# Probabilities-times-values products in pairs, and expert outputs returned by gathers inside the next attention

## The chip, the cores and the metric

One core of a Trainium2 chip runs the whole kernel in one launch. The metric is device time in microseconds; the profiled execution is one run, shown by its span and by its time from start to end. The engines are TensorE (PE), VectorE (DVE), ScalarE (ACT), GpSimd (POOL) and SyncE (SP); each runs its own list of instructions in order, and they meet at semaphores. DMAs are issued from SP's and POOL's lists.

## The reference

The input is 16 sequences of 256 tokens of width 128. Four sublayers follow, each of the form `x = x + layernorm(f(layernorm(x)))`:

```python
x = x + _layernorm(attention_0(_layernorm(x)))      # 16 heads of width 8, projection W_o
x = x + _layernorm(experts_top1(_layernorm(x)))     # 8 experts 128 -> 512 -> 128
x = x + _layernorm(attention_1(_layernorm(x)))      # the same heads, causal, no projection
x = x + _layernorm(two_experts_plus_shared(_layernorm(x)))

def experts_top1(x):
    probs = softmax(x @ router_W + router_b)
    e = argmax(probs)
    return probs[e] * (relu(x @ W1[e] + b1[e]) @ W2[e] + b2[e])
```

`_layernorm(x)` is `(x - mean) / sqrt(var + 1e-5)`, without weights.

## The kernel before

**Attention.** Both attentions work batch by batch in a software pipeline written out by hand: in iteration i (from -4 to 16) batch i+4 is normalised ("prepare"), i+3 projected, i+2 and i+1 get their row maxima, i is attended, i-1 finished. An iteration has 16 slots in the first attention and 12 in the causal one. In each slot TensorE does transposed scores of the attended batch (`scores_T`, L1589, and a mask matmul L1586 when causal), whatever else is due in the slot, and scores of a later batch (`scores`, L1569, mask L1566). VectorE takes the row maxima of the scores (L1173), ScalarE the exponentials of the transposed scores (L972). Scores have two PSUM banks, transposed scores three. The maxima of a batch are split into three bfloat16 parts on POOL (`split_max`, L788 to L794), transposed on PE (L1530) and sent by SP as extra rows of the stacked queries (L621); `scores_T` of slot 0 waits for them.

The product with the values is done by `p_v(b, m)` (L1604) for each quarter of the heads and each half of the keys, m = 0 to 7: four heads at once on 32-column tiles, float32, eight passes. `pv_slot` says in which slot each of the eight groups stands: slots 3, 5, 7, ... 17 in the first attention (17 is slot 1 of the next iteration), 3, 4, 6, 7, 9, 10, 12, 13 in the second. The two halves of the keys (even m, odd m) add up in one PSUM region.

GpSimd's work in an iteration is, in this order: the low parts of Q and K (`split_low`), `split_max`, `pre_norm` of the prepared batch (L763, L764, L768; PE transposes its result, L1539, in slot 0 of the next iteration) and `post_norm` of the finished batch (L801 to L810).

**Experts.** Tokens are sorted by expert into 39 tiles of 128. For each tile SP copies the expert's packed weights (578 KB) within SBUF into a ring of four (L670), when the tile four before has left it; POOL gathers the tokens (`gather`, L846); PE transposes them (L1696), and multiplies by both weights (L1704, L1713), two, one and no tiles ahead; VectorE adds the bias into a ring of four output tiles `s_y` (L1398). POOL then scatters each output tile to token order in DRAM (`give_back`, L853), with `gather` of a later tile and `give_back` in turn. SP waits for all scatters and loads the result in eight blocks of four tiles (512 tokens). ScalarE multiplies each by its gate (`gate_results`, L1061), VectorE takes mean and variance and normalises (`route_post_stats`, `route_post_moments`, `route_post_norm`), POOL takes the power and adds to x (`route_post`, `route_add`). Block 0 is done ahead of iteration -4 of the second attention, the rest within it, by the table

```python
RESULTS_IN = {-3: (1,), -2: (2, 3), -1: (4, 5), 0: (6, 7)}
```

Block k holds batches 2k and 2k+1, so the block must be added before batch 2k is prepared in iteration 2k-4. The last sublayer (800 to 971 us) runs over the blocks.

Of the kernel before, what the change touches and what calls it, by code (L numbers as in the profile page):

```python
# [11 lines left out]
P = 128  # L12
D = 128
# [90 lines left out]
class RoutedSignals:  # L104


    def __init__(self, sem):
# [32 lines left out]
        self.gated = sem("r_gated")  # L140
# [9 lines left out]
        self.w_in = [sem(f"r_w_in{i}") for i in range(PACK_RING)]  # L150
        self.returned = [sem(f"r_returned{i}") for i in range(PACK_RING)]
        self.loaded = [sem(f"r_loaded{k}") for k in range(BLOCKS)]
# [75 lines left out]
class Attention:  # L228
# [3 lines left out]
    def __init__(self, causal, done, units_done):  # L232
# [16 lines left out]
        self.pv_slot = [u + 2 for u in lasts]  # L249
# [28 lines left out]
def sandwich_kernel(nc, x_in, w_qkv0, w_o, b_o, r_w, r_b, fw1, fb1, fw2, fb2, w_qkv1, b_qkv1,  # L278
                    gate_w, ew1, eb1, ew2, eb2, sw1, sb1, sw2, sb2, out):
    with ExitStack() as ctx:  # L280
# [72 lines left out]
        gate = sb("gate", [P, TILES])[:]  # L353
# [10 lines left out]
        places_i = y[:].rearrange("p a t d -> p (a t d)")[:, D:D + SLOT_TILES].bitcast(mybir.dt.int32)  # L364
        numbers_i = y[:].rearrange("p a t d -> p (a t d)")[:, 2 * D:2 * D + 2 * TILES].bitcast(mybir.dt.int32)\
            .rearrange("p (s t) -> p s t", s=2)
        places = sb("places", [P, SLOT_TILES])
# [17 lines left out]
        owner = sb("owner", [P, SLOT_TILES], mybir.dt.uint32)  # L385
# [20 lines left out]
        unowned = carve(sorting, SLOT_TILES)  # L406
# [30 lines left out]
        results = carve(routed_results, TILES, D)  # L437
# [18 lines left out]
        routed_y = nc.dram_tensor("routed_y", [(TILES + SLOT_TILES) * P, D], FP32, kind="Internal").ap()  # L456
# [25 lines left out]
        RESULTS_IN = {-3: (1,), -2: (2, 3), -1: (4, 5), 0: (6, 7)}  # L482
# [75 lines left out]
        def run_attention(eng, a, iteration, before=lambda i: None):  # L558
# [3 lines left out]
            for i in range(-4, 2):  # L562
                before(i)
                iteration(*attention_schedule(a, i, i), i)
# [11 lines left out]
        def _(sp):  # L576
# [40 lines left out]
            def attention(a):  # L617
# [29 lines left out]
                def iteration(prepare, project, find_max, fold_max, attend, finish, i=None):  # L647
# [24 lines left out]

            for k in range(2, BLOCKS):
                store(k)
# [10 lines left out]
            for ring in range(PACK_RING):  # L685
                sp.wait_ge(rt.returned[ring], 16 * len(range(ring, SLOT_TILES, PACK_RING)))
            for k in range(BLOCKS):
                sp.dma_start(results[:, k * TPK:(k + 1) * TPK, :],
                             routed_y[k * BLOCK:(k + 1) * BLOCK, :].rearrange("(t p) d -> p t d", p=P)).then_inc(rt.loaded[k], 16)
# [23 lines left out]
        def _(pool):  # L713
# [8 lines left out]
            pool.iota(places_i, pattern=[[P, SLOT_TILES]], base=TILES * P + 1, channel_multiplier=1).then_inc(consts_pool, 1)  # L722
            pool.iota(ids_i[:], pattern=[[1, P]], base=0, channel_multiplier=0).then_inc(consts_pool, 1)
            pool.iota(rank_i[:], pattern=[[-1, EXPERTS]], base=EXPERTS, channel_multiplier=0).then_inc(consts_pool, 1)
            pool.wait_ge(consts_pool, 11)
# [11 lines left out]
            pool.tensor_copy(places[:], places_i).then_inc(consts_pool, 1)  # L737
# [10 lines left out]
            def route_post(k):  # L748
                pool.wait_ge(rt.post_ve, 2 * (k + 1))
                power(r_rstd[:, TPK * k:TPK * (k + 1)], r_ve[:, TPK * k:TPK * (k + 1)]).then_inc(rt.post_pow, 1)  # L750

            def route_add(k):
                block = bass.ds(k * TPK, TPK)
                pool.wait_ge(rt.post_norm, TPK * (k + 1))
                pool.tensor_tensor(x[:, block, :], x[:, block, :], results[:, block, :], ALU.add).then_inc(rt.x_out, TPK // TPB)

            def attention(a, before=lambda i: None):
# [54 lines left out]
                def iteration(prepare, project, find_max, fold_max, attend, finish, i=None):  # L812
                    results_in = RESULTS_IN.get(i, ()) if a.causal else ()
# [6 lines left out]
                    for k in results_in[:1]:  # L820
                        route_post(k)
# [4 lines left out]
                    for k in results_in[1:]:  # L826
                        route_post(k)
                    for k in results_in[:1]:
                        route_add(k)
# [4 lines left out]
                    for k in results_in[1:]:  # L834
                        route_add(k)
# [986 lines left out]
```

## Time and profile before

| | us |
|---|---|
| median of 3 runs (967.49 to 968.11) | 967.83 |
| the profiled execution | 972.87 |
| its span, first to last instruction | 971.1 |
| PE busy | 846.1 |
| DVE busy | 555.9 |
| ACT busy | 471.8 |
| POOL busy | 451.5 |

The busy times are sums over the whole span, and the stages have different limits. In the span the first attention reaches to about 320 us, routing and sorting to 360, the expert tiles to 462, the second attention to about 800 and the last sublayer to the end. Times inside the trace are measured from the start of the span.

### The profile page before, as it was taken

The page shows a single profiled execution, that of the slowest core. Times are in us where ns is not written, and L with a number is a line of the kernel's source. Part 1 is how long each engine was busy: PE and PEld are TensorE (multiplying, and loading weights), DVE is VectorE, ACT ScalarE, POOL GpSimd, SP SyncE. Part 2 cuts the span into 40 slices and gives each one's busy share as a digit, 9 for nine tenths or more (in the row PEclk, how much of TensorE's full clock was granted, in tenths as well). Part 3 has the DMA queues.
Part 4 walks back from the last instruction along what each step waited for, and adds up shares of the span by engine and source line. Part 5 has one row for each costly group of instructions (what it writes and reads, how often), then busy time and mean ns, then how long its engine had stood idle before and what let it go on. Part 6 is the DMA issues. An engine that isn't in the chain of part 4 may idle for free.

```text
span 971.1 us, 21673 instructions
## 1 busy us (share of the span) xinstructions
PE 846.1 (87%) x7074; PEld 561.3 (58%) x7074; DVE 555.9 (57%) x1631; ACT 471.8 (49%) x958; POOL 451.5 (46%) x646
## 2 busy tenths in 40 slices
PE   3799999999999319888158999999999999999995
PEld 2365555555556218778134566666666567777774
DVE  2778888888894363333268867676766432233321
ACT  2166767777665103333213555556555644444441
POOL 5334545455333127776355645454543343334440
PEclk8599999999997559999657999999999999999998
DMA  3454545452301027776642332323232000000000
GB/s 101 135 142 121 146 114 149 109 152 88 115 25 56 11 103 252 288 280 234 171 128 69 92 109 86 115 83 114 84 113 71 3 1 11 12 11 11 11 11 22
DMA packets 70857, 95.96 MB, mean 99 GB/s; under 512 B 8067, under 2 KB 58531, under 8 KB 66179
## 3 DMA queue, kind: packets, MB, share of 16 engines
q1 hardware_dynamic: 68291, 89.95, 30.0%
q0 software_dynamic: 2496, 5.12, 2.0%
q8 instruction: 39, 0.64, 0.3%
q14 instruction: 31, 0.25, 0.1%
HBM read 51.74 MB, written 19.33 MB: 73 GB/s over the span
## 4 chain that ended last, share of the span: by engine, by line
PE 70%; DVE 10%; POOL 8%; issue 6%; DMA 5%; ACT 1%; SPq 1%; POOLq 0%; DVEq 0%; ACTq 0%
PE banks L1604 12%; PE banks L1589 10%; PE banks L1569 10%; PE banks L1779 8%; PE banks L1770 7%; PE banks L1586 4%; PE banks L1546 3%; PE banks L1566 3%; PE banks L1614 3%; DVE nmax L1173 2%; POOL routed_y L853 2%; POOL work L846 2%; DMA work<-routed_x,token 2%; DMA q_stack<-qk_dram 2%; PE banks L1704 1%
## 5 line engine op out<-in xcount | busy, mean ns | idle before, releaser
L1173 DVE TENSOR_REDUCE nmax<-banks 128x2 f32<-128x512 f32 (+1 forms) x448 | 299.8, 686 | 122.7 <-PE banks L1569 119.6
L972 ACT ACTIVATE stage<-banks 128x512 f32<-128x512 f32 x448 | 261.6, 598 | 169.9 <-PE banks L1589 167.7
L1569 PE MATMUL banks<-k_stack,q_stack 72*128 72x256 bf16 (+1 forms) x1024 | 181.2, 271 | 11.5 <-DMA q_stack<-qk_dram 6.2
L1589 PE MATMUL banks<-q_stack,k_stack 75*128 75x256 bf16 (+1 forms) x1024 | 174.8, 264 | 0.0
L1604 PE MATMUL banks<-stage,v 128*32 128x256 f32 (+1 forms) x2048 | 152.4, 370 | 0.1
L1589 PEld LDWEIGHTS banks<-q_stack,k_stack 75*128 75x128 bf16 x1024 | 86.0, 99 | 65.8 <-ACT stage L972 35.0
L1569 PEld LDWEIGHTS banks<-k_stack,q_stack 72*128 72x128 bf16 x1024 | 92.1, 101 | 52.0 <-DVE nmax L1173 23.4
L1779 PEld LDWEIGHTS banks<-late 128*128 128x128 f32 x768 | 98.9, 192 | 38.2 <-issue 38.2
L775 POOL TENSOR_TENSOR work<-work 128x512 f32<-128x512 f32 x32 | 37.1, 1158 | 157.1 <-DVE work L1165 157.1
L1080 ACT ACTIVATE late<-banks,late 128x512 f32<-128x512 f32 x96 | 66.0, 687 | 83.0 <-PE banks L1770 83.0
L1779 PE MATMUL banks<-late 128*128 128x128 f32 x768 | 99.8, 275 | 0.0
L1770 PE MATMUL banks<-late 128*128 128x512 f32 x192 | 95.9, 595 | 0.0
L1566 PE MATMUL banks<-mask_q,ident_bf 128*128 128x256 bf16 (+1 forms) x192 | 62.5, 326 | 8.4 <-DVE nmax L1173 7.1
L1604 PEld LDWEIGHTS banks<-stage,v 128*32 128x32 f32 x2048 | 40.7, 108 | 50.5 <-issue 33.0
L1586 PE MATMUL banks<-mask_k,ident_bf 128*128 128x256 bf16 (+1 forms) x192 | 61.1, 318 | 2.0 <-DMA q_stack<-mT 1.9
L1445 DVE TENSOR_TENSOR late<-banks,late 128x512 f32<-128x512 f32 x8 | 5.5, 692 | 89.7 <-PE banks L1779 89.7
L1392 DVE TENSOR_SCALAR work<-banks,late 128x128 f32<-128x128 f32 x78 | 23.8, 348 | 54.7 <-PE banks L1704 53.6
L801 POOL TENSOR_TENSOR post_rstd<-post_ve,neg_half 128x2 f32<-128x2 f32 x32 | 22.6, 708 | 65.4 <-DVE post_nmean L1221 65.4
L979 ACT ACTIVATE work<-banks 128x512 f32<-128x512 f32 x64 | 38.2, 597 | 23.0 <-PE banks L1604 21.5
L900 POOL TENSOR_TENSOR late<-late,neg_half 128x4 f32<-128x4 f32 x8 | 8.1, 1018 | 87.2 <-DVE late L1455 87.2
L846 POOL DMA_INDIRECT work<-routed_x,token x39 | 37.9, 973 | 20.4 <-issue 11.3
L1539 PE MATMUL banks<-ident,xn 128*128 128x128 f32 x64 | 14.5, 314 | 37.0 <-POOL xn L768 37.0
(199 smaller groups left out, 1297.1 us busy)
## 6 DMA issues: line engine op xcount, KB each, us to landing
late<-late SPq DMA_DIRECT2D x39, 578.0 KB, 3.5
k_stack<-qk_dram SPq DMA_DIRECT2D x96, 192.0 KB
q_stack<-qk_dram SPq DMA_DIRECT2D x96, 192.0 KB
qk_dram<-work SPq DMA_DIRECT2D x64, 192.0 KB, 2.3
late<-L_ffn_W SPq DMA_DIRECT2D x16, 256.0 KB, 6.0
late<-routed_y SPq DMA_DIRECT2D x8, 256.0 KB, 4.7
out<-x SPq DMA_DIRECT2D x7, 256.0 KB, 2.3
x<-L_attn_x SPq DMA_DIRECT2D x3, 512.0 KB, 8.0
```

The costliest lines, as they stand in the source:

```text
L846: pool.indirect_dma_start(s_x[:, ring, :], None, routed_x, bass.IndirectOffsetOnAxis(token[:, s:s + 1], 0))\
L972: act.activation(probs[:, m % RING, j:j + heads, q0:SEQ], ps_st[:, a.bank(b, u, T_BANKS), 0:heads * (SEQ - q0)].rearrange("p (h q) -> p h ...
L979: act.activation(oT[:, half], ps_o, ACT.Copy).then_inc(sig.o_sb, 1)
L1080: act.activation(f_h[:, u % 4, :], hidden_bank(u), ACT.Relu, bias=mb1[:, u // FC, u % FC:u % FC + 1])\
L1173: dve.tensor_reduce(nmax[:, b.pair, qt, h:h + heads], ps_s[:, a.bank(b, u, S_BANKS), :].rearrange("p (h k) -> p h k", h=heads), AX.X, ALU.max,
L1566: pe.matmul(bank[:, :, keys - P:keys], ident_bf[:], mask_q[:].unsqueeze(1).to_broadcast([P, heads, P]), start=True, stop=False, skip_group ...
L1569: last = pe.matmul(bank[:, h, :], q_stack[0:STACK, b.ring, h0 + h, qt * P:(qt + 1) * P], k_stack[0:STACK, b.ring, h0 + h, 0:keys], start=n ...
L1586: pe.matmul(bank[:, :, 0:P], ident_bf[:], mask_k[:].unsqueeze(1).to_broadcast([P, heads, P]), start=True, stop=False, skip_group_check=True)
L1589: last = pe.matmul(bank[:, h, :], k_stack[0:SHIFT + PARTS, b.ring, h0 + h, kt * P:(kt + 1) * P], q_stack[0:SHIFT + PARTS, b.ring, h0 + h, ...
L1604: last = pe.matmul(ps_o[VW * j:VW * (j + 1), quarter % 2, q0:SEQ], v[:, b.ring, kt, quarter * HPQ + j, :], probs[:, m % RING, j, q0:SEQ], ...
L1770: pe.matmul(hidden_bank(u), mw1[:, m, c * P:(c + 1) * P], f_xT[:, pair, m, :], start=True, stop=True)\
L1779: last = pe.matmul(y_bank(pair)[:, t, :], f_h[:, u % 4, t * P:(t + 1) * P], mw2[:, m, c, :], start=u == 0 and t == 0, stop=u == UNITS - 1, ...
```

## The change

1. Both halves of the keys of a quarter of heads are multiplied in the same slot, one group right behind the other: `pv_slot` becomes 5, 5, 9, 9, 13, 13, 17, 17 and 4, 4, 7, 7, 10, 10, 13, 13.
2. Output tiles of the experts are written by SP, in sorted order, with a plain DMA (`keep`) behind the weight load that waits for the same tile. POOL's `give_back` is gone; all 39 gathers of tokens stand in a row, each waiting only for its ring buffer.
3. When all are written, POOL gathers the outputs of a block back to token order with four indirect DMAs (`take_back`), into one of two buffers `back`: blocks 0 and 1 ahead of the second attention, block 2 in iteration -2, block 3 in 0, and 4 to 7 in iterations 2, 4, 6, 8. The block is normalised and added one iteration later (-3, -1, 1, 3, ...; block 0 ahead of -4, as before). SP's eight loads are gone.
4. ScalarE's multiplication by the gate is gone. A layernorm of gate times y equals one of y with 1e-5 divided by the squared gate, so VectorE keeps 1e-5 times the squared sum of exponentials (`gate_eps`) and adds it to the variance.
5. The tables that the scatter needed (`places`, `unowned`, `owner`) go, `slot_of` comes.

```diff
-        self.pv_slot = [u + 2 for u in lasts]
+        self.pv_slot = [lasts[m + 1 - m % 2] + 2 for m in range(PVS)]
...
-        results = carve(routed_results, TILES, D)
+        back = carve(routed_results, 2, TPK, D)
...
-        RESULTS_IN = {-3: (1,), -2: (2, 3), -1: (4, 5), 0: (6, 7)}
+        RESULTS_IN = {-3: (1, 1), -1: (2, 0), 1: (3, 1)}
+        RETURNS = {-2: (2, 0), 0: (3, 1)}
...
                 for j in range(RING):
-                    iteration(*attention_schedule(a, turn * RING + (2 + j), 2 + j))
+                    results_of = (turn * (RING // 2) + (4 + j // 2), j // 2) if a.causal and j % 2 else None
+                    returns_of = (turn * (RING // 2) + (4 + j // 2), j // 2) if a.causal and j % 2 == 0 else None
+                    iteration(*attention_schedule(a, turn * RING + (2 + j), 2 + j), None, results_of, returns_of)
...
+            def keep(s, n):
+
+                sp.dma_start(sorted_y[bass.ds(n * P, P), :], s_y[:, s.ring, :]).then_inc(rt.returned[s.ring], 16)
+
...
                 for j in range(PACK_RING):
-                    load(sorted_tile(turn, j, PACK_RING))
+                    s = sorted_tile(turn, j, PACK_RING)
+                    load(s)
+                    keep(s, turn * PACK_RING + j)
...
                     if fold_max:
                         split_max(fold_max)
...
-                    for k in results_in[:1]:
-                        route_add(k)
+                    if result is not None:
+                        route_add(*result)
+                    if returned is not None:
+                        take_back(*returned)
                     if prepare:
                         pre_norm(prepare)
                     if finish:
                         post_norm(finish)
...
-            def give_back(s):
-
-                ring = s % PACK_RING
-                pool.wait_ge(rt.y_sb, s + 1)
-                pool.indirect_dma_start(routed_y, bass.IndirectOffsetOnAxis(owner[:, s:s + 1], 0), s_y[:, ring, :], None)\
-                    .then_inc(rt.returned[ring], 16)
+            def take_back(k, pair):
+
+                if isinstance(k, int):
+                    slots = slot_of[:, k * TPK:(k + 1) * TPK]
+                else:
+                    slots = slot_now[:]
+                    pool.tensor_copy(slots, slot_of[:, bass.ds(k * TPK, TPK)]).then_inc(rt.slots_copied, 1)
+                    wait_alone(pool, rt.slots_copied, k - 3, consts)
+                for t in range(TPK):
+                    pool.indirect_dma_start(back[:, pair, t, :], None, sorted_y,
+                                            bass.IndirectOffsetOnAxis(slots[:, t:t + 1], 0))\
+                        .then_inc(rt.loaded[k] if isinstance(k, int) else rt.loaded_rest, 16)
...
+                pool.wait_ge(rt.owners, 1)
+                for s in range(SLOT_TILES):
+                    gather(s)
                 pool.wait_ge(rt.owners, 2)
-
-                for s in range(PACK_RING):
-                    gather(s)
-                for s in range(SLOT_TILES + 1):
-                    if s + PACK_RING < SLOT_TILES:
-                        gather(s + PACK_RING)
-                    if s >= 1:
-                        give_back(s - 1)
+                for ring in range(PACK_RING):
+                    pool.wait_ge(rt.returned[ring], 16 * len(range(ring, SLOT_TILES, PACK_RING)))
+                take_back(0, 0)
+                take_back(1, 1)
...
-                dve.tensor_scalar(r_ve[:, block], r_mv[:, pair, :, 1], EPS, None, ALU.add).then_inc(ready, 1)
+                if gated:
+                    dve.tensor_tensor(r_ve[:, block], r_mv[:, pair, :, 1], gate_eps[:, block], ALU.add).then_inc(ready, 1)
...
-            RESULT_SLOTS = ({2: route_post_stats, 3: route_post_moments, 6: route_post_norm},
-                            {4: route_post_stats, 5: route_post_moments, 9: route_post_norm})
+            RESULT_SLOTS = {2: route_post_stats, 3: route_post_moments, 6: route_post_norm}
```

## Rows read from the trace of the kernel before

**Rows 1.** both attentions' stretches: us, busy us per engine, granted clock, DMA share
```profile
140.00:275.00 135.00, 133.88 (x1265) 77.46 (x1264) 110.67 (x287) 94.76 (x195) 63.82 (x108) 1.00 0.39 113
...
560.00:770.00 210.00, 208.06 (x2216) 130.84 (x2214) 140.81 (x376) 123.10 (x231) 99.46 (x170) 1.00 0.29 89
```

**Rows 2.** timeline of PE, first attention: start, us, instruction, count
```profile
149.50 0.38 PE L1569 MATMUL banks<-k_stack,q_stack 72*128 72x256 bf16 x2
149.81 0.64 PE L1604 MATMUL banks<-stage,v 128*32 128x256 f32 x8
150.38 0.39 PE L1589 MATMUL banks<-q_stack,k_stack 75*128 75x256 bf16 x2
```

**Rows 3.** chain in order of time, expert stage; start us, us, what
```profile
369.07 4.35 DMA late<-late
...
384.68 0.99 POOL routed_y L853
385.97 0.97 POOL work L846
```

**Rows 4.** timeline of PE, the first expert tiles
```profile
370.35 0.27 PE L1696 MATMUL banks<-ident,work 128*128 128x128 f32 x1
...
372.25 0.27 PE L1696 MATMUL banks<-ident,work 128*128 128x128 f32 x1
373.66 1.02 PE L1704 MATMUL banks<-work,late 128*128 128x128 f32 x7 [1.14 <-DMA late<-late]
```

**Rows 5.** chain in order of time, hand-over and ramp of the second attention
```profile
462.42 2.27 DMA routed_y<-stage,owner
...
507.55 1.71 PE banks L1546 x4
...
544.88 0.92 PE banks L1546 x4
```

**Rows 6.** timeline of DVE after the experts; [idle before <-releaser]
```profile
469.06 0.87 DVE L1110 BATCH_NORM_STATS2 r_st<-late 128x6 f32<-128x128 f32 x4 [7.20 <-ACT late L1061]
...
471.85 1.12 DVE L1135 TENSOR_SCALAR late<-late,r_nmean,r_rstd 128x128 f32<-128x128 f32 x4 [1.17 <-POOL r_rstd L746]
```

**Rows 7.** timeline of PE, first attention's last iterations, half clock
```profile
306.10 1.08 PE L1604 MATMUL banks<-stage,v 128*32 128x256 f32 x8
...
317.05 1.94 PE L1604 MATMUL banks<-stage,v 128*32 128x256 f32 x16
```

**Rows 8.** timeline of DVE, an iteration of the first attention
```profile
191.81 0.69 DVE L1173 TENSOR_REDUCE nmax<-banks 128x2 f32<-128x512 f32 x1 [0.86 <-PE banks L1569]
...
194.31 2.47 DVE L1173 TENSOR_REDUCE nmax<-banks 128x2 f32<-128x512 f32 x4
```

**Rows 9.** timeline of PE, the same iteration
```profile
191.39 0.38 PE L1569 MATMUL banks<-k_stack,q_stack 72*128 72x256 bf16 x2
```

**Rows 10.** timeline of PE, second attention, slot 11 to the next slot 0
```profile
639.27 0.38 PE L1569 MATMUL banks<-k_stack,q_stack 72*128 72x256 bf16 x2
639.73 0.28 PE L1586 MATMUL banks<-mask_k,ident_bf 128*128 128x256 bf16 x1
...
640.07 0.39 PE L1539 MATMUL banks<-ident,xn 128*128 128x128 f32 x2
```

**Rows 11.** timeline of SP's queue, the same iteration
```profile
636.76 0.81 SPq L621 DMA_DIRECT2D q_stack<-mT  x1
```

**Rows 12.** SyncE's waits: us in total, times, longest us
```profile
SPq L670 <- DVE stage L1398: 51.3, 35, 14.9
```

**Rows 13.** DMA issues: out<-in, count, KB each, median us to landing
```profile
late<-late SPq DMA_DIRECT2D x39, 578.0 KB, 3.5
```

**Rows 14.** timeline of POOL, the same iteration of the second attention
```profile
634.54 0.25 POOL L794 TENSOR_TENSOR nmax_parts<-nmax_rest,nmax_parts 128x32 bf16<-128x32 f32 x1
635.71 0.71 POOL L763 TENSOR_TENSOR rstd<-ve,neg_half 128x2 f32<-128x2 f32 x1 [0.92 <-DVE nmean L1157]
...
637.15 0.61 POOL L768 TENSOR_TENSOR xn<-xn,rstd 128x256 f32<-128x256 f32 x1
```

More of the change, by code:

```diff
@@ L150, in __init__ @@
         self.w_in = [sem(f"r_w_in{i}") for i in range(PACK_RING)]
+        self.slots_copied = sem("r_slots_copied")
         self.returned = [sem(f"r_returned{i}") for i in range(PACK_RING)]
-        self.loaded = [sem(f"r_loaded{k}") for k in range(BLOCKS)]
+        self.loaded = [sem(f"r_loaded{k}") for k in range(4)]
+        self.loaded_rest = sem("r_loaded_rest")
 class LastSignals:
@@ L563, in run_attention @@
                 before(i)
-                iteration(*attention_schedule(a, i, i), i)
+                iteration(*attention_schedule(a, i, i), i, RESULTS_IN.get(i) if a.causal else None,
+                          RETURNS.get(i) if a.causal else None)
             turns = (BATCHES - 5) // RING
@@ L680, in _ @@
                 for j in range(PACK_RING):
-                    load(sorted_tile(turn, j, PACK_RING))
+                    s = sorted_tile(turn, j, PACK_RING)
+                    load(s)
+                    keep(s, turn * PACK_RING + j)
             for s in range(PACK_RING * (turns + 1), SLOT_TILES):
                 load(sorted_tile(0, s))
[L685 to L689, printed above, removed]
+                keep(sorted_tile(0, s), s - PACK_RING)
+            for s in range(SLOT_TILES - PACK_RING, SLOT_TILES):
+                sp.wait_ge(rt.y_sb, s + 1)
+                keep(sorted_tile(0, s), s)
             after(sp, rt.y_sb, SLOT_TILES)
@@ L819, in iteration @@
                         route_rstd(k)
[L820 to L821 removed]
+                    if result is not None:
+                        route_post(result[0])
                     if fold_max:
@@ L825, in iteration @@
                         route_rstd(k)
-                    for k in results_in[1:]:
-                        route_post(k)
-                    for k in results_in[:1]:
-                        route_add(k)
+                    if result is not None:
+                        route_add(*result)
+                    if returned is not None:
+                        take_back(*returned)
                     if prepare:
@@ L1055, in routed @@
                 run_tiles(act, tile_xT, tile_hidden, None)
-            def gate_results(k):
-                act.wait_ge(rt.loaded[k], 16)
-                for t in range(k * TPK, (k + 1) * TPK):
-                    act.activation(results[:, t, :], results[:, t, :], ACT.Copy, scale=gate[:, t:t + 1]).then_inc(rt.gated, 1)
-            def neighbours(i):
-                if i == -4:
-                    act.wait_ge(rt.gates, 1)
-                    gate_results(0)
-                else:
-                    for k in RESULTS_IN.get(i, ()):
-                        gate_results(k)
             attention(att[0], arrange_next)
             routed()
-            attention(att[1], neighbours)
+            attention(att[1])
             def hidden(k, u):
@@ new lines, in route_post_moments, with route_post_norm @@
+            def route_post_moments(k, pair):
+                if isinstance(k, int) and k == 0:
+                    dve.wait_ge(rt.gates, 1)
+                block_moments(k, pair, rt.post_stats, rt.post_mv, rt.post_ve, gated=True)
+            def route_post_norm(k, pair):
+                dve.wait_ge(rt.post_pow, k + 1)
+                for t in range(TPK):
+                    tile = bass.ds(k * TPK + t, 1)
+                    rows = back[:, pair, t, :]
+                    dve.tensor_scalar(rows, rows, r_nmean[:, tile], r_rstd[:, tile], ALU.add, ALU.mult).then_inc(rt.post_norm, 1)
@@ L1251, in iteration @@
                                     step(steps[i, slot])
-                        for k, steps in zip(RESULTS_IN.get(i, ()) if a.causal else (), RESULT_SLOTS):
-                            if slot in steps:
-                                steps[slot](k)
+                        if result is not None and slot in RESULT_SLOTS:
+                            RESULT_SLOTS[slot](*result)
                 run_attention(dve, a, iteration, before)
```

69 lines of the change are left out of this document (30 added, 39 removed).

## The prediction

> **What bounds the kernel now.** I read the table of stretches first. In the first attention (140 to 275 us) and the second (560 to 770 us) TensorE is busy 99% of the time at a granted clock of 1.00, i.e. at 2.4 GHz, while VectorE is busy 82% and 67% [rows 1]. So an edit there counts if it shortens TensorE's own row of work or makes it wait.
>
> Next the timeline of TensorE around a probabilities-times-values group (L1604, eight passes on 32-column tiles). The scores before it start at 149.50 and the next scores at 150.38; two such 256-column matmuls without a group between them take 0.22 us, so one group costs 0.88 - 0.22 = 0.66 us [rows 2].
>
> Then the chain in order of time between the attentions. In the expert stage GpSimd alternates scatters (L853) and gathers (L846), each about 0.98 us busy and 0.3 us to the next: 384.68 to 385.97 is 1.29, so 2.57 us per expert tile [rows 3]. TensorE needs 1.90 us per tile where nothing holds it up (370.35 to 372.25) [rows 4]. Six gathers go ahead of the first scatter, so 39 scatters and 33 gathers follow: 72 x 1.29 = 92.9 us for the 38 steps from the first tile to the last, 2.45 each. The stage is bound by GpSimd's issue.
>
> Last, the chain from 462 on. The last scatter lands 2.27 us after its issue; the QK projections of the second attention's iterations -1 and 1 are 37.3 us apart (507.55 to 544.88), 18.7 per iteration [rows 5]. VectorE's rows between the stages show 7.20 us of idle up to 469.06, so the last expert output was done at 461.86, and block 0 is normalised from 471.85, 10.0 us after that [rows 6].
>
> **1. Paired products.** What a pair saves is one entry and one exit. Two groups that already stand together are in the profile: at 1.2 GHz eight passes last 1.08 us and sixteen 1.94 us [rows 7], so the second adds 0.86, or 0.43 at 2.4 GHz, instead of 0.66. A pair costs 1.09, saving 0.23; four pairs per batch, 0.92 us. That is the whole gain where TensorE alone sets the pace.
>
> First attention: it doesn't quite. Scores use two banks, so scores of slot n+2 wait for the row maximum of slot n. Row maxima in a row come every 0.60 us (four in 2.47, one alone 0.69), a maximum starts 0.42 after its scores start (191.39 to 191.81), and its bank is free about 0.74 after that start (its 0.69 and an estimated 0.05) [rows 8, 9]. A slot without a group is 0.44 of TensorE. Four bare slots with one pair: scores at 0, 0.44, 1.16, 1.76 (the last two held by maxima that start at 0.42 and 1.02), end at 1.76 + 0.44 + 1.09 = 3.29. With two single groups: 4 x 0.44 + 2 x 0.66 = 3.08. So a bare quarter gets 0.21 slower: the pair lets maxima pile up between groups. Other matmuls fill that hole. From the 0.43 of two passes in a row, a float32 pass of 256 columns is 0.215 and one of 128 columns 0.11; so the QK projection's four passes are 0.87 and the transposes and small projections, of two or four passes, 0.22 to 0.45. With those of each quarter in their slots (2 to 5: 0.87 and 0.44; 6 to 9: 0.22, 0.45, 0.45; 10 to 13: 0.24, 0.44; 14 to 1: 0.23) the same rule gives 4.44 against 4.39, 3.97 against 4.20, 3.53 against 3.76, 3.29 against 3.31: -0.43 us per batch, 15 batches, **-6.5**. Bounds: +0.84 per batch (+12.6) if nothing fills the holes, -0.92 (-13.8).
>
> Second attention: with a mask matmul each (0.11) a slot is 0.66 of TensorE against 0.60 of a maximum, so no hole. But slot 0 waits for the column maxima sent by SyncE at 636.76: the scores at 639.27 would let it go on at 639.49, and it starts at 639.73 [rows 10, 11]. The path from the maxima's transpose in slot 9 is a latency, and the pair in slot 10 only lengthens the wait. Three pairs count: 0.69 per batch, 15 batches: **-10.4** (bounds 0 and -13.8).
>
> **2. Expert outputs.** The scatter leaves GpSimd, which then needs 1.29 us per tile and is no bound. The write goes to SyncE behind each weight load. SyncE now waits 51.3 us over 35 loads, 14.9 of them once [rows 12], so 1.07 per tile; it is occupied some 1.4 of 2.45 us. One more issue, at most 0.81 [rows 11], makes 2.2: no later than the pace taken below, but close. The bytes stay the same. What is late next: the weights, which can be loaded only when the tile four before has left the ring. At a pace of 1.90 the fifth tile waited 1.14 to 1.3 us for them (373.66 instead of 372.36) [rows 4]; that load landed 4.35 after its issue at 369.07 [rows 3], the median is 3.5 [rows 13]. The wait spans two tiles, so the pace that the ring allows is 1.90 + 1.3/2 = 2.55 at the slow landing and 1.90 + (1.3 - 0.85)/2 = 2.12 at the median. Landings lengthen as tiles come faster, so I take 2.25: 38 x 0.20 = **-7.4** (bounds 0 and -14). The Trainium skill's DMA: Bandwidth & Descriptors, Anatomy of one DMA, fits a GpSimd-issued transfer as 2.0 us plus bytes over 436 GB/s; for 592 KB that is an estimated 3.4 us. By it the pace would be 2.06 and the gain 14.6; the measured 3.5 and 4.35 decide.
>
> Four small operations go (a constant's index fill and cast before the first matmul, two steps before the first gather), each about as long as the 0.25 us row of 128x32 elements [rows 14] and half overlapped: **-0.5** (bounds 0 and -1).
>
> **3. Hand-over.** Now: last output to normalising, 10.0 us. After: the plain write lands in about 2.3 (as the scatter did), then GpSimd issues the gathers of blocks 0 *and* 1, eight at 1.28 less the last gap of 0.3, before it comes to block 0's power of about 1.05: 2.3 + 9.9 + 1.05 = 13.2. The ScalarE gating that goes was on the old path but buys nothing: after four gathers (5.1), their landing (2.3) and statistics (1.6) the moments are there at 11.3, before GpSimd is free at 12.2. **+3.1** (bounds +1 and +5).
>
> **4. Ramp.** Iterations -1 and 0 lose the second block of statistics and normalising on VectorE (0.87 + 1.12, and moments [rows 6]), some 2.7 us each, but -2 and 0 get GpSimd gathers instead. Of the two times 18.7 us I take half of what VectorE sheds: **-2.6** (bounds 0 and -5.4).
>
> **5. Gathers in the loop.** In every second iteration four gathers stand on GpSimd after the maxima split and *before* the pre-norm. Now the split ends at 634.79, the pre-norm runs from 635.71 to 637.76 (2.05) [rows 14], and TensorE transposes its result at 640.07 [rows 10]: 2.3 us of slack. After: split ends at 634.33 (two pairs earlier), 0.4 for the copy of the slots, 4 x 1.28, pre-norm 2.05: 641.9, against a transpose due at 640.07 - 0.69 = 639.4. TensorE, in order, stands 2.5 us. Behind the pre-norm only the post-norm waits, which is not due. Four such iterations: **+10.0** (bounds 0 and 4 x 5.1 = +20).
>
> **6. Results in the loop.** In the other iterations (1, 3, 5, 7, 9) VectorE gets 0.87 + 0.4 + 0.3 + 1.12 = 2.7 us more in two lumps, and GpSimd a power and an addition; the power pushes the maxima split, thus the slot 9 transpose, by about 0.4. Two banks forgive some 1.4 us of the larger lump. I take 1.3 per iteration between 0.2 and 2.7: **+6.5** (bounds +1 and +13).
>
> Sum: -0.5 - 6.5 - 10.4 - 7.4 + 3.1 - 2.6 + 10.0 + 6.5 = -7.8. The profiled execution took 972.87 us (span 971.1); it becomes about 965.1. Against the median of 967.83: **960.0**.
>
> **The rivals.** (a) GpSimd's gathers are hidden after all, because the pre-norm's result isn't needed at once or the write-back is paced otherwise: -10, 950. For it: the slack of 2.3 us; against: the order of issue. (b) Row maxima pace the first attention and the pairs give nothing there: 966.5. For it: the bare quarter; against: the extra matmuls sit in the holes. (c) The weight ring keeps the expert stage at 2.45: 967.4. For it: the 4.35 landing. (d) The other side: each gather in the loop is held up by VectorE. Against it: the expert stage's gathers kept to 1.29 with VectorE at work [rows 3]; for it: in the loop VectorE is busy 67% [rows 1]. If each waits out one row maximum (0.69), a take-back costs 2.8 more, and six of them 16.6: 976.6. It decides from 1.3 us more per take-back on (7.8 / 6). The Trainium skill's SBUF: State Buffer, SBUF: two separate sides, says GpSimd cannot write descriptors while VectorE holds their shared port pair; Who interferes with whom excepts this reduction on trn2, and no run here shows it yet.
>
> **The numbers.** Forecast 0.44, (a) 0.18, (b) 0.14, (c) 0.11, (d) 0.13. A measurement here tells 0.2%, 1.9 us, from no change: faster is below 965.9, slower above 969.8. The forecast and (a) are faster, (b) half, (c) half and otherwise even, (d) slower in all but a tenth or two: faster 0.75, same 0.11, slower 0.14. Bounds of the single terms, which partly cancel, give the forecast 950 to 967; the range reaches halfway into (a) and (d): 945 to 973.
>
> **What would show it.** Right: L1604 in runs of sixteen; first attention iterations shorter by about 0.4 us; expert tiles every 2.25 us with TensorE waiting for weight loads; normalising of block 0 some 13 us after the last output; in the second attention iterations alternating, with a 2.5 us TensorE wait for GpSimd's pre-norm at slot 0 in every second one and score matmuls waiting for row maxima in the others. Wrong: no such wait (a), an unchanged first attention (b), unchanged tiles (c), gathers well over 1.3 us apart (d).

## The result and the profile after

The changed kernel took 996.84 us (median of four runs, 990.4 to 1005.59) against 967.97 of the kernel before. It is slower: the ratio is 1.0249, 95% interval 1.015 to 1.0348. That ratio is one of means and leaves out the run of 1005.59, which fell in a slower state of the chip. The forecast was 960.0 with a range of 945 to 973: sign and size were wrong. The changed kernel's runs scatter, so a difference from its median is good to a few microseconds; beside the larger ones below stand the stages of the traces. The profiled execution took 997.68 us (span 995.9, against 971.1 before). The two spans, cut at the first and last transposes of the row maxima in each attention and at the first-layer matmuls of the first and last expert tile, with what the prediction's terms make of each stage:

| Stage (us) | before | after | difference | forecast |
|---|---|---|---|---|
| start, to the first maxima transpose | 42.7 | 43.0 | +0.3 | -0.5 |
| first attention | 245.5 | 242.5 | -3.0 | -6.5 |
| routing and sort | 76.0 | 73.9 | -2.1 | 0 |
| expert tiles | 94.4 | 98.3 | +3.9 | -7.4 |
| hand-over and ramp | 60.0 | 65.9 | +5.9 | +0.5 |
| second attention | 243.7 | 265.5 | +21.8 | +6.1 |
| last feed-forward | 208.9 | 206.9 | -2.0 | 0 |

The table of stretches (us; busy us of PE, PE weight loads, VectorE, ScalarE, GpSimd; granted clock; DMA share; GB/s), to hold against [rows 1]:

```profile
140.00:267.00 127.00, 121.57 (x1217) 80.02 (x1219) 105.67 (x268) 89.38 (x188) 61.22 (x105) 1.00 0.41 119
...
545.00:710.00 165.00, 144.60 (x1467) 100.47 (x1468) 106.57 (x316) 82.26 (x155) 96.16 (x147) 0.92 0.32 92
```

TensorE was 99% busy in the second attention; now it is 88%, and its clock is no longer 1.00. Its waits there, from the list of waits (us in total, times, longest):

```profile
PE banks L1538 <- POOL xn L773: 12.5, 5, 2.8
PE banks L1565 <- DVE nmax L1174: 6.5, 9, 0.8
```

Five waits for GpSimd's pre-norm: the first 1.67 us, the other four 2.63 to 2.75. A sixth stands ahead of this stretch, in the ramp: 4.25 us up to 511.32, behind the gathers of iteration -2. GpSimd's timeline around one (start, us, instruction, [idle before]), which answers to [rows 14]:

```profile
577.71 0.24 POOL L799 TENSOR_TENSOR nmax_parts<-nmax_rest,nmax_parts 128x32 bf16<-128x32 f32 x1
...
578.90 1.08 POOL L860 DMA_INDIRECT late<-sorted_y,slot_now  x1 [0.81 <-POOL slot_now L857]
580.28 0.94 POOL L860 DMA_INDIRECT late<-sorted_y,slot_now  x1 [0.30 <-issue]
...
582.78 0.94 POOL L860 DMA_INDIRECT late<-sorted_y,slot_now  x1 [0.30 <-issue]
583.75 0.74 POOL L768 TENSOR_TENSOR rstd<-ve,neg_half 128x2 f32<-128x2 f32 x1
...
585.23 0.61 POOL L773 TENSOR_TENSOR xn<-xn,rstd 128x256 f32<-128x256 f32 x1
```

The gathers stand 1.25 to 1.38 us apart between the maxima split and the pre-norm, as the prediction had them. And TensorE's timeline across the wait, to hold against [rows 10]:

```profile
582.76 0.38 PE L1588 MATMUL banks<-q_stack,k_stack 75*128 75x256 bf16 x2
585.89 0.69 PE L1538 MATMUL banks<-ident,xn 128*128 128x128 f32 x2 [2.75 <-POOL xn L773]
...
587.23 0.64 PE L1588 MATMUL banks<-q_stack,k_stack 75*128 75x256 bf16 x2
...
588.43 1.51 PE L1603 MATMUL banks<-stage,v 128*32 128x256 f32 x16
...
592.44 0.38 PE L1588 MATMUL banks<-q_stack,k_stack 75*128 75x256 bf16 x2
```

The same two score matmuls take 0.38 us before the wait, 0.64 after it and 0.38 again six microseconds later. The table of stretches has the reason (same columns as above):

```profile
588.00:590.00 2.00, 2.00 (x20) 0.75 (x19) 0.69 (x1) 0.50 (x1) 0.73 (x1) 0.50 0.50 156
...
592.00:594.00 2.00, 2.00 (x20) 1.80 (x18) 1.47 (x6) 1.37 (x4) 0.00 (x0) 1.00 0.02 4
```

The granted clock is 0.50, which is 1.2 GHz instead of 2.4, and comes back by 592. With each of the five waits such a stretch stands in the trace (from 547.1, 584.6, 625.6, 659.7 and 700.7), 27.3 us in all. Half of it, 13.7 us, is an estimate from above of what is lost (the clock of 0.92 over 165 us above says 13.2): the stretches from 584.6 and 659.7 begin 1.3 and 1.5 us before the wait ends, when TensorE is idle anyway. Iterations, measured from one maxima transpose in slot 9 to the next, alternate between 16.03 and 21.1 to 22.1 us; before they were 16.2 to 16.4.

In the expert stage the chain in order of time (start, us, what) runs through SyncE's queue:

```profile
400.07 0.43 SPq L678
...
400.63 0.87 SPq L671
...
401.95 0.53 SPq L673
...
402.67 0.44 SPq L678
...
403.25 0.84 SPq L671
```

L671 is the load of the next tile's expert number into a register, L673 the weight load's issue, L678 the issue of the plain write. From one write to the next is 2.60 us, on average over the 38 steps 98.3 / 38 = 2.59, and SyncE waits no more, against [rows 12], but for once at the start and three times at the end:

```profile
SPq L673 <- DVE stage L1397: 14.8, 1, 14.8
SPq L678 <- DVE stage L1397: 3.8, 3, 1.9
```

The number's load is what grew. The views of its line, after and then before (nanoseconds, minimum / median / maximum):

```profile
L671 SPq TENSOR_LOAD <-expert x39: 291/853/1018, 342.2 to 453.3; - x39
```

```profile
L668 SPq TENSOR_LOAD <-expert x39: 263/291/558, 346.8 to 451.8; - x39
```

Last, the hand-over, in the chain in order of time, which answers to [rows 5, 6]:

```profile
461.08 1.55 DMA sorted_y<-stage
...
463.58 0.94 POOL late L860
...
467.32 6.77 DMA late<-sorted_y,slot_of
474.12 0.88 DVE r_st L1125 x4
...
475.86 1.05 POOL r_rstd L751
```

The fourth gather lands 6.77 us after its issue, so statistics begin at 474.12 and the power that the prediction had right behind the eighth gather (which ends at 473.26) comes 2.6 us later.

### The profile page after: what moved, and what is told of

It reads as the page before. It is cut to its first block, busy times and chain, and to the rows that moved or that the text cites. A ratio compares the mean times of both kernels' runs of the same rounds, so it can differ in the third digit from the quotient of the medians.

```text
span 995.9 us, 21797 instructions
## 1 busy us (share of the span) xinstructions
PE 827.7 (83%) x7074; PEld 585.2 (59%) x7074; DVE 554.1 (56%) x1630; ACT 459.2 (46%) x926; POOL 442.9 (44%) x641
## 4 chain that ended last, share of the span: by engine, by line
PE 49%; DVE 11%; POOL 11%; SPq 10%; issue 10%; DMA 8%; ACT 1%; POOLq 0%; DVEq 0%; ACTq 0%
PE banks L1778 8%; PE banks L1769 7%; PE banks L1603 7%; PE banks L1568 7%; PE banks L1588 6%; DMA q_stack<-qk_dram 4%; SPq L671 4%; PE banks L1545 3%; DVE nmax L1174 3%; DMA q_stack<-mT 3%; POOL late L860 2%; SPq L673 2%; PE banks L1585 2%; SPq L678 2%; POOL work L780 2%
## 5 line engine op out<-in xcount | busy, mean ns | idle before, releaser
L1568 PE MATMUL banks<-k_stack,q_stack 72*128 72x256 bf16 (+1 forms) x1024 | 183.8, 274 | 15.9 <-DMA q_stack<-qk_dram 7.8
L1603 PE MATMUL banks<-stage,v 128*32 128x256 f32 (+1 forms) x2048 | 127.4, 368 | 1.4 <-ACT stage L979 1.4
L1588 PEld LDWEIGHTS banks<-q_stack,k_stack 75*128 75x128 bf16 x1024 | 90.7, 100 | 50.9 <-issue 25.5
L1603 PEld LDWEIGHTS banks<-stage,v 128*32 128x32 f32 x2048 | 54.5, 111 | 49.6 <-issue 17.9
L1585 PE MATMUL banks<-mask_k,ident_bf 128*128 128x256 bf16 (+1 forms) x192 | 62.1, 323 | 3.7 <-DMA q_stack<-mT 2.2
L1703 PE MATMUL banks<-work,late 128*128 128x128 f32 x312 | 45.3, 290 | 17.5 <-DMA late<-late 12.4
L1703 PEld LDWEIGHTS banks<-work,late 128*128 128x128 f32 x312 | 39.4, 198 | 24.7 <-ACT work L1042 14.6
```

The source lines that it names most:

```text
L1568: last = pe.matmul(bank[:, h, :], q_stack[0:STACK, b.ring, h0 + h, qt * P:(qt + 1) * P], k_stack[0:STACK, b.ring, h0 + h, 0:keys], start=n ...
L1585: pe.matmul(bank[:, :, 0:P], ident_bf[:], mask_k[:].unsqueeze(1).to_broadcast([P, heads, P]), start=True, stop=False, skip_group_check=True)
L1588: last = pe.matmul(bank[:, h, :], k_stack[0:SHIFT + PARTS, b.ring, h0 + h, kt * P:(kt + 1) * P], q_stack[0:SHIFT + PARTS, b.ring, h0 + h, ...
L1603: last = pe.matmul(ps_o[VW * j:VW * (j + 1), quarter % 2, q0:SEQ], v[:, b.ring, kt, quarter * HPQ + j, :], probs[:, m % RING, j, q0:SEQ], ...
L1703: last = pe.matmul(tile_hidden_bank(s, c), tile_pack[:, s.ring, W1_AT + c * P:W1_AT + (c + 1) * P], s_xT[:, s.pair, :], start=True, stop=True)
```

## The experiments

Times are medians; ratios are to the kernel before, in the same group of runs (968.8, 968.7 and 969.1 us). Nothing but these edits differs from the kernel named.

**Pairs alone** (kernel before).

```
-        self.pv_slot = [u + 2 for u in lasts]
+        self.pv_slot = [lasts[m + 1 - m % 2] + 2 for m in range(PVS)]
```

> The kernel before with the paired products alone, in both attentions; nothing else of the change. The prediction's terms for the pairs were -6.5 and -10.4, that is 951. Theory from the trace of the changed kernel (first attention 3.0 us shorter from its first to its last maxima transpose, plain iterations of the second attention 15.45 against 16.32): -3.0 and some 12 x 0.87, so about 954, and the second attention's iterations all near 15.45. Rival: the pairs pay only where something else has already slackened the loop, and the second attention keeps 16.3 per iteration: about 964.

957.55 us, ratio 0.9879 (0.9855 to 0.9902): 11 us gained where the forecast had 16.9. The second attention falls from 243.7 to 235.3 us, with iterations of 15.5 to 15.8. The first falls not at all (246.3), though its steady iterations take 15.92 instead of 16.34.

**Pairs in the second attention alone** (kernel before).

```
+        self.pv_slot = [lasts[m + 1 - m % 2 if causal else m] + 2 for m in range(PVS)]
```

> The kernel before with paired products in the second attention alone. Theory (in the first attention the pairs save 0.42 us per steady iteration, but its first six lose that again to waits for the stacked Q and K): the first attention keeps 245.5 us, the second takes 235, and the total is that of the run with both pairs or 2 to 4 us more, 957 to 961. Rival (the first attention's pairs carry their forecast of 6.5): 963 to 964.

957.85 us, ratio 0.9899 (0.987 to 0.9928): the same as with both pairs. So the first attention's pairs bring nothing that can be measured; the two intervals are each about 5 us wide. Where their 0.42 us per steady iteration goes, TensorE's waits from 42 to 145 us say, first with both pairs, then with the second alone:

```profile
PE banks L1569 <- DMA q_stack<-qk_dram: 3.2, 4, 1.6
PE banks L1589 <- DMA q_stack<-mT: 1.0, 4, 0.3
```

```profile
PE banks L1569 <- DMA q_stack<-qk_dram: 0.9, 1, 0.9
```

In the first six iterations the shorter products run into the stacked Q and K that a DMA brings. Those iterations differ from run to run: with the pairs the first attention's profiled times lie between 242.4 and 248.1 us.

**Gathers at the head of GpSimd's iteration** (changed kernel).

```
+                    if returned is not None:
+                        take_back(*returned)
                     if project:
                         split_low(project)
...
-                    if returned is not None:
-                        take_back(*returned)
                     if prepare:
                         pre_norm(prepare)
```

> The changed kernel with the take-back of a block at the head of GpSimd's iteration, ahead of the split of Q and K, instead of ahead of the pre-norm; the same gathers, the same bytes. Theory (the place of the gathers makes TensorE wait for the pre-norm, and the wait brings its clock down): the five long iterations fall from 21-22 us to about 16, no stretch at granted clock 0.5 between 540 and 710 us, time about 970. Rival (the gathers cost whatever their place, by GpSimd's time or by the DMA engines): the cost moves to the split of Q and K and the time stays above 988.

971.46 us, ratio 1.0032 (1.0004 to 1.0059): 25.4 us less than the changed kernel. Granted clock 1.00 from 545 to 710, iterations of 16.2 and 16.9. The second attention takes 242.4 us; with pairs alone it was 235.3, so gathers and results cost 7.1 us here and 30.2 in the changed kernel. Their number and bytes are not the matter, their place is. The ramp's wait of 4.25 us is gone too: hand-over and ramp take 62.1 us instead of 65.9. What stays shows in TensorE's waits: the row maxima and, in its new place, the maxima split.

```profile
PE banks L1565 <- DVE nmax L1174: 7.2, 10, 0.8
PE banks L1529 <- POOL nmax_parts L799: 3.1, 4, 0.8
```

**Two gathers at the head, two in the old place** (changed kernel).

```
+                        take_back(*returned, slice(0, 2))
                     if project:
                         split_low(project)
...
-                        take_back(*returned)
+                        take_back(*returned, slice(2, TPK))
                     if prepare:
                         pre_norm(prepare)
```

> The changed kernel with two of the four gathers of a block at the head of GpSimd's iteration and two where the change has them, ahead of the pre-norm. Theory (a wait of 2.7 us less 2 x 1.25 is 0.2 us, and such a wait leaves the clock alone): no stretch at granted clock 0.5 between 540 and 710, iterations of 16 to 16.5, 968 to 973. Rival (each gather ahead of the pre-norm costs its share): half of the 25 us stays, 982 to 986.

972.31 us, ratio 1.0026 (0.999 to 1.0062), granted clock 1.00. Two gathers in the old place cost nothing that can be measured; four cost 25 us. The price is not per gather: it begins where the slack ends.

**Filler, in the wrong iteration** (changed kernel).

```
+                    for _ in range(22 if filled else 0):
+                        pe.matmul(bank[:, 0:SEQ], ident_bf[:], mask_k[:].unsqueeze(1).to_broadcast([P, 2, P]),
+                                  start=True, stop=True)
                     pe.wait_ge(sig.xn_ready, b.n + 1)
...
+                            xn_transpose(project, returned is not None)
```

> The changed kernel with 22 extra matmuls of 256 columns (0.11 us each, 2.4 us in all) on TensorE ahead of its wait for the pre-norm in every iteration that takes a block back; they write a bank that the transposes overwrite, so the output is unchanged. GpSimd's delay stays. Theory (half of what a take-back costs is the clock that falls to half after the wait): the stretches at granted clock 0.5 between 545 and 705 us (27 us in all, half of that lost) go, about 13 us less, 983 to 985. Rival (the wait alone costs, the clock is a side show): 996 or more.

1005.85 us, ratio 1.0382 (1.0343 to 1.0422). This tells nothing of the theory: GpSimd takes a block back late in one iteration, and the transposes that wait stand at slot 0 of the next. The filler fell into iterations without a wait, made each of them 2.4 us longer (18.43 instead of 16.04) and left the four long waits (2.71 to 2.81 us) and their half-clock stretches as they were.

**Filler in the wait** (changed kernel, with the same 22 matmuls as in the run before; the line shown is the one that differs from it).

```
+                            xn_transpose(project, result is not None and i != -3)
```

> The changed kernel with the same 22 extra matmuls (2.4 us) as in the run before, now in the iterations whose transposes come late: those that follow a take-back. The waits of 2.7 us for the pre-norm shrink to about 0.3, filled with matmuls whose results are overwritten; the pre-norm is as late as ever. Theory (half of a take-back's cost is the clock that falls after the wait): the stretches at granted clock 0.5 between 545 and 705 us go and the long iterations fall from 21-22 us to 18.5-19, about 13 us less, 983. Rival (the wait is the whole cost and the fall of the clock is not its consequence): 996 or more and the stretches stay.

982.82 us, ratio 1.0161 (1.0096 to 1.0227): 14.0 us less than the changed kernel. In the two traces the second attention is 10.2 us of that (265.5 to 255.2); the rest lies in other stages. GpSimd is as late as before; TensorE's timeline has 2.57 us of filler in the place of the wait and everything behind it at full speed:

```profile
575.70 0.38 PE L1591 MATMUL banks<-q_stack,k_stack 75*128 75x256 bf16 x2
575.92 2.57 PE L1537 MATMUL banks<-mask_k,ident_bf 128*128 128x256 bf16 x22
578.76 0.44 PE L1541 MATMUL banks<-ident,xn 128*128 128x128 f32 x2 [0.28 <-POOL xn L773]
...
580.13 0.86 PE L1606 MATMUL banks<-stage,v 128*32 128x256 f32 x16
```

The long iterations take 19.3 to 19.5 instead of 21.1 to 22.1, and the granted clock from 545 to 710 is 1.00. So the clock's fall follows from the idle wait. Its 10.2 us are a little under half of the 23.1 by which the second attention falls when the gathers move (265.5 to 242.4). That the medians' 14.0 comes so near the 13.7 of the half-clock stretches is in part chance.

**Plain writes issued by ScalarE** (changed kernel).

```
+            def keep(s):
+                act.wait_ge(rt.y_sb, s.n + 1)
+                act.dma_start(sorted_y[bass.ds(s.n * P, P), :], s_y[:, s.ring, :]).then_inc(rt.returned[s.ring], 16)
...
+                run_tiles(act, tile_xT, tile_hidden, None, keep)
```

In ScalarE's order the write stands two tiles behind the hidden units; SyncE's `keep` goes.

> The changed kernel with the plain write of each expert tile issued by ScalarE (after the hidden units of the tile two later) instead of by SyncE; all else alike. Theory (SyncE's own row of work, 2.65 us per tile with an expert number load that went from 0.3 to 0.85 us, is what paces the expert tiles): the number load falls back to about 0.3, the tiles come every 2.25 to 2.45 us instead of 2.66, 8 to 15 us less, 982 to 989. Rival (the bytes of the weights, or the DMA engines, pace them): 2.6 per tile and 994 to 998.

973.55 us, ratio 1.0062 (1.003 to 1.0094): 23.3 us less than the changed kernel, more than expected. The 38 steps of the tiles take 79.8 us instead of 98.3, 2.10 each, and TensorE is busy 78.1 of 82 us there. The number's load falls to a median of 382 ns. So 18.5 us belong to the tiles. Another 6.0 are in the second attention of this trace (259.4), which the edit does not touch: its first wait, 1.61 us, left the granted clock at 1.00, where the one of 1.67 in the changed kernel did not.

**The write ahead of the weight load** (changed kernel).

```
                 after(sp, rt.y_sb, s.n - PACK_RING + 1)
+                keep_too()
                 sp.dma_start(tile_pack[:, s.ring, :], pack[:, bass.ds(e, 1), :].rearrange("p e w -> p (e w)"))\
...
-                    load(s)
-                    keep(s, turn * PACK_RING + j)
+                    load(s, lambda: keep(s, turn * PACK_RING + j))
```

> The changed kernel with SyncE's two issues per expert tile in the other order: the plain write of the old tile first, then the weight load of the new one, so that the expert number of the next tile is read behind the weight load, as in the kernel before. Theory (the number's load is slow because it stands right behind the write's issue): it falls from 0.85 to about 0.3 us, tiles every 2.1 to 2.3 us instead of 2.66, 982 to 989. Rival (two issues per tile make it slow, in either order): 0.85 and 2.65 stay, 994 to 998.

983.96 us, ratio 1.0138 (1.0101 to 1.0175): 12.9 us less than the changed kernel by an exchange of two issues. The tiles take 87.1 us, 2.29 each, 11.2 less than in the changed kernel. SyncE waits for the tiles again, 25.8 us in 25 waits, and the load's line reads

```profile
L671 SPq TENSOR_LOAD <-expert x39: 264/284/563, 347.7 to 447.1; - x39
```

So the load is slow behind the write's issue and not behind the weight load's; why, no run here says.

**Both edits: gathers at the head, writes by ScalarE.**

> The changed kernel with both edits of the first group: take-backs at the head of GpSimd's iteration, and the plain writes issued by ScalarE. Theory (the two causes are separate): the gains add, 996.8 - 25.4 - 23.3 = 948. Rival (they overlap, the earlier tiles only meet a later wait): 955 to 965.

950.21 us, ratio 0.9804 (0.9768 to 0.9841): 46.6 us less than the changed kernel, where 48.7 was the sum. The tiles take 80.1 us and the second attention 240.4, each about as with its own edit alone. The causes are separate.

**The last feed-forward's weights behind the gathers** (on top of both).

```
-            after(sp, rt.y_sb, SLOT_TILES)
+            for k in range(2):
+                sp.wait_ge(rt.loaded[k], 16 * TPK)
```

> The run with both edits (take-backs at the head of GpSimd's iteration, plain writes issued by ScalarE), and the eleven weight loads of the last feed-forward issued by SyncE only when the gathers of blocks 0 and 1 have landed, instead of ahead of them. Theory (the fourth gather landed 6.8 us after its issue because those loads hold the DMA engines, so the hand-over is 3 us longer than GpSimd's issue makes it): the gathers land within 3 us, block 0's power follows the eighth gather at once, time from the last tile to the first maxima transpose about 59 instead of 61.8, total 947 to 948. Rival (GpSimd's eight issues set the hand-over): 950, unchanged.

947.24 us, ratio 0.978 (0.9745 to 0.9815). Hand-over and ramp fall from 61.8 to 59.8 us. The chain in order of time shows the eighth gather and the power back to back; the second fence is the list of DMA issues (count, median us to landing; 4.5 at that place in the changed kernel):

```profile
443.00 1.58 DMA sorted_y<-stage
...
454.27 0.94 POOL late L852
455.21 0.03 issue
455.24 1.06 POOL r_rstd L743
```

```profile
late<-sorted_y,slot_of POOLq DMA_INDIRECT x8, 2.5
```

**The same with two gathers at the head and two in the old place.**

> As the run before, with two gathers of a block at the head of GpSimd's iteration and two ahead of the pre-norm. Theory (no wait long enough to matter in either place): pairs of iterations 32.9 instead of 33.2 us, 946 to 948. Rival (the two late gathers bring waits and a lower clock back): over 950.

948.82 us, ratio 0.9777 (0.9752 to 0.9802): no difference to the run before.

**Results spread over slots** (on top of that).

```
-            RESULT_SLOTS = {2: route_post_stats, 3: route_post_moments, 6: route_post_norm}
+            RESULT_SLOTS = {5: route_post_moments}
+            for t in range(TPK):
+                RESULT_SLOTS[1 + t] = lambda k, pair, t=t: route_post_stats(k, pair, range(t, t + 1))
+            for t in (0, 2):
+                RESULT_SLOTS[10 + t // 2] = lambda k, pair, t=t: route_post_norm(k, pair, range(t, t + 2))
...
-                    if result is not None:
-                        route_post(result[0])
                     if fold_max:
                         split_max(fold_max)
+                    if result is not None:
+                        route_post(result[0])
...
                     if finish:
                         post_norm(finish)
+                    if result is not None:
+                        route_add(*result)
```

> As the run before, with a block's results spread on VectorE (one tile's statistics in each of slots 1 to 4, two tiles' normalising in each of slots 10 and 11) and GpSimd's power after the maxima split, its addition after the post-norm. Theory (the two waits of 0.7 us for row maxima in each iteration with results come from the lumps of four instructions): they go, iterations with results fall from 16.9 to about 16.2, five of them, 943 to 944. Rival (the lumps cost only what VectorE's work costs anyway): 946 to 948, unchanged; if the power after the split makes the pre-norm late, above 950.

937.83 us, ratio 0.966 (0.9638 to 0.9683): the best of all, 31 us under the kernel before and 59 under the changed one. TensorE's waits from 530 to 690 us, without the edit and with it:

```profile
PE banks L1565 <- DVE nmax L1174: 7.3, 10, 0.8
PE banks L1585 <- DMA q_stack<-mT: 2.7, 5, 0.7
```

```profile
PE banks L1592 <- DMA q_stack<-mT: 2.7, 4, 0.8
```

The waits for row maxima are gone. In the two traces the second attention goes from 240.7 to 235.6 us and hand-over and ramp from 60.6 to 57.5; that is 8.3 of the medians' 11 us, and the rest was not traced to a stage. The edit also moves GpSimd's power and addition, and no run parts the two.

## Why the prediction was wrong, by its own steps

The second attention's +21.8 us is the sum of three measured parts: pairs -8.4 (243.7 to 235.3), results, with the gathers at the head, +7.1 (to 242.4), and late gathers +23.1 (to 265.5). The forecast had -10.4, +6.5 and +10.0. So the loop's miss is step 5; step 2 is the other large one.

**Step 5, gathers in the loop: the wait was right, its price was not.** The forecast wait of 2.5 us at slot 0, four times, came as 2.63 to 2.75, 10.8 us where 10.0 was said. Two things were put at nothing. Each of these waits also brought TensorE from 2.4 to 1.2 GHz, which the filler run prices at 10.2 us in the stage. And the gathers of iteration 0, which step 4 counts to the ramp, made a fifth wait of 1.67. Waits of 12.5 us and 10.2 for the clock make 22.7 of the 23.1. The Trainium skill's TensorE: Matmul & The Clock Gate, HAM oscillation — how this bites in real kernels, says that a loop in which TensorE waits for data each turn can start each turn at the lower clock and so pay for it every time; the trace agrees, five waits and five such stretches (in three other runs the short wait had none). The term's upper bound, +20, falls short of the 23.1 too: it counted the gathers' time on GpSimd and nothing behind it.

**Step 2, expert outputs: the bound moved to SyncE.** SyncE's row was put at 2.2 us per tile, "no later than the pace taken below, but close". It is 2.6, mainly as the load of the expert number takes 0.85 us behind the write's issue instead of 0.29, so the waits of [rows 12] were used up. That turned -7.4 into +3.9. The pace behind it was better than forecast: with SyncE relieved the tiles come every 2.10 us, 14.6 us less than before, where the ring of weights was said to allow 2.25 (bounds 2.12 to 2.55). The weights land in 3.5 us there, as before; they do not land later as the tiles come faster, and TensorE waits only 1.4 us for them in the stage. The pace of 2.06 that the prediction set aside comes nearest, partly by luck, as the weights hardly bind any more. The Trainium skill's Perfetto Trace Analysis, What "DMA-bound" means, counts among the ways of being bound by DMA that the issuing engine's queue is solid with issues, and its DMA Optimizations proposes to spread them over the engines that can issue. The trace agrees in part: SyncE had no wait left and ScalarE as the issuer gave 18.5 us of the tiles back, but the two issues are only 0.97 of SyncE's 2.60 us per tile (0.53 and 0.44). Rival (c), tiles unchanged, came near the time of the stage for another reason.

**Step 3, hand-over: a late landing.** The eight gathers took GpSimd 9.7 us, as said, but a landing of 2.3 us was taken from a scatter with the DMA engines idle. The last feed-forward's weights, issued just ahead, made it up to 6.8; issued behind the gathers, they left it at 2.5. After the last output the forecast had 13.2 us to the normalising; it is 15.9 (461.06 to 476.94).

**Step 4, ramp: a wait put at nothing.** Hand-over alone is all of the stage's +5.9, so of the -2.6 nothing is to be seen. The gathers of iteration -2, named but not priced, stand ahead of the pre-norm like those in the loop, and TensorE waited 4.25 us behind them. Without that wait, with the gathers at the head, the stage is 3.8 us shorter.

**Step 1, pairs: half right.** The second attention's -10.4 stands against 8.4 and 7.6 us of its stage in the two pair runs, whose medians fall by 11; 15.65 against 16.32 is 0.67 per iteration, forecast 0.69. The first attention's steady iterations gain 0.42, forecast 0.43, but the first six can give it back to the DMA of the stacked Q and K: -6.5 came as -3.0 in the changed kernel's trace and as nothing in the pair runs. The bare-quarter argument about row maxima was not what took it.

**Step 6, results in the loop: about right.** Each block's two lumps on VectorE make two waits for row maxima, 0.69 and 0.75 to 0.77 us, some 1.45 in all, where 1.3 was said. They fall on either side of the maxima transpose in slot 9, from which iterations are measured, so neither kind of iteration shows both. Spreading the lumps takes them away and 5.1 us off the stage, and the forecast was +6.5: mechanism and size fit as far as that run, which also moves GpSimd's power and addition, can tell.

**Rivals.** (a), gathers hidden, is nearly what the other order on GpSimd shows. (b), nothing from the pairs in the first attention, holds for its total and not by its reason. (d) gave the right sign by a wrong cause: the gathers keep 1.25 us beside a busy VectorE, and no run shows them held up.

## What to carry to other kernels

The waits of 2.6 to 2.8 us on a TensorE that was otherwise busy without a break were paid for twice here: the idle time, and the matmuls behind it at half clock. How much of the second part there is shows when the wait is filled with matmuls whose result is overwritten. Work put on an engine that is off the critical path has to fit the slack of the next thing behind it in that engine's order; the same four gathers per block cost some 25 us in all in one place and little in another. A queue that is "close" to the pace is a bound until its whole row of work (register loads, issues, branches) has been measured in the new order.

## What was not expected of the hardware

The register load from the expert table took 0.28 us behind the issue of a 578 KB weight load and 0.85 behind the issue of a 64 KB write, with the same two issues per tile in either order; with the writes on ScalarE's queue it took 0.38.

In the changed kernel, the two runs on SyncE's and ScalarE's issues and the first filler run, all sixteen waits of 2.63 to 2.83 us in the loop came with a stretch at granted clock 0.50. The shorter wait that precedes them did so in the changed kernel alone (1.67 us); in the other three runs it was 1.61, 1.64 and 1.81 us and left the clock at 1.00, as did waits of 0.4 to 0.8 us in the runs without late gathers. Why one of four differed, no run says.

Gathers of 64 KB that landed in 2.5 us alone took 3.0 to 6.8 beside the last feed-forward's weights.
